# Cross-attention and mixture-of-experts block on one core: splitting of the context tile moved behind splitting of the normalised key on ScalarE and VectorE

## The chip, the cores and the metric

The kernel runs on one core of a Trainium2 chip. The metric is the device time of one execution in microseconds, lower is better. The core's engines each work through an instruction stream of their own in order, and wait for one another only through semaphores: TensorE (PE) for the products, VectorE (DVE), ScalarE (ACT), GpSimd (POOL), and SyncE (SP), whose queue issues the plain transfers.

## The reference

`x` is 4 batches of 512 rows of 512 numbers; `ctx` is 4 batches of 1601 rows of 512, of which 257 are image rows and 1344 are text rows. In short:

```python
h = layernorm(x)
q = rms_norm(h @ q_w.T + q_b) * norm_q_w                  # 16 heads of 32
k = rms_norm(txt @ k_w.T + k_b) * norm_k_w;      v = txt @ v_w.T + v_b
ki = rms_norm(img @ k_img_w.T + k_img_b) * norm_k_img_w;  vi = img @ v_img_w.T + v_img_b
x = x + (attention(q, k, v) + attention(q, ki, vi)) @ o_w.T + o_b
h = layernorm(x)
x = x + experts(h, top 4 of 32, capacity 80) + silu(h @ sg.T) * (h @ su.T) @ sd.T
```

## The kernel before

The program has two parts, attention and feed-forward. The attention part (the only one touched) goes through the 4 batches, called batch 0 to 3 here. Each batch has a **projection stage**, in which keys, values and queries are made, and an **attention stage**, in which scores, exponentials and weighted sums are made. For precision a fp32 operand is split into a high and a low fp16 half, and each product is made of three fp16 products (high·high, high·low, low·high), which is 12 matmuls of 128x512 for a tile of 128 rows.

The projection stage is written out by hand in `SLOTS` = 17 slots, i = 0 to 16. Thirteen of them (`KV_SLOT` = 0 to 7, 9, 11, 13, 15, 16) take one tile of 128 context rows and give its keys and values; the four others (`Q_SLOT` = 8, 10, 12, 14) take 128 rows of `x` and give queries. `KV_AT` maps a slot to its context tile. The two outputs of a slot are a key (or query) tile, which is normalised, split and turned, and a value tile.

For the key tile of slot i the work goes round four engines:

- ScalarE `ctx_high` (L496) copies the fp32 context tile `raw` to fp16, VectorE `ctx_low` (L636) makes the low half. TensorE's `key(i)` waits for the low half (semaphore `c_lo`) and makes the product (`product`, L903; `mixed`, L912, for the one tile that holds text and image rows).
- VectorE `key_raw(i)` (L653) takes the product out of PSUM and adds the bias. ScalarE `key_square(i)` (L514) sums the squares, GpSimd `key_scale(i)` (L435, L438) makes the reciprocal root, VectorE `key_norm(i)` (L666) scales.
- ScalarE `key_high(i)` (L509) and VectorE `key_low(i)` (L672) split the normalised tile. TensorE `turn_keys(i)` (L962) transposes both halves into one PSUM bank, and VectorE `key_store(i)` (L683) copies them out. The bank is shared: `turn_keys(i)` waits for `key_store(i-1)` (semaphore `k_out`).

Each engine has its own list of what it does in slot i. TensorE: `key(i)`, `turn_keys(i-2)`, the value product of slot i-1, and further work. ScalarE: `ctx_high` of slot i+1, `value_out` (L504, the value tile of slot i-2 out of PSUM), `key_high(i-1)`, `key_square(i)`. VectorE: `ctx_low` of slot i+1, `key_low(i-1)`, `key_raw(i)`, `key_store(i-2)`, `key_norm(i)`. SyncE loads the context tile of slot i+2 when the low half of the tile that had the same buffer is done.

Further work of the queries (`x_stats`, L688; `x_normed`, L693; `x_low`, L697) lies in the slots 3 to 12. In batches 1 to 3 the end of the batch before lies between as well: `spread` (L983) and `weigh` (L702 to L706) in slots 1 to 4, `out_high` (L527) and `out_low` (L711) in slots 2 to 5, output products in slots 6, 7, 10 and 11, then `out_rows` (L716), a layer norm (L721, L727), its split (L532, L732), transposes (`turn_out`, L1008) and `norm_store` (L537). In batch 0 the splitting of the weights lies there instead (L491, L631).

Of the kernel before, what the change touches and what calls it, by code (L numbers as in the profile page):

```python
# [50 lines left out]
KV_AT = {s: k for k, s in enumerate(KV_SLOT)}  # L51
# [105 lines left out]
def attention_program(nc, m, d, x1_dram, x2_dram, table, out, s_turned, s_xr):  # L157

    with ExitStack() as ctx:
# [97 lines left out]
        def upto(eng, sem, n):  # L257

            if n > 0:
                eng.wait_ge(sem, n)  # L260

        def slot(bb, i):
            return bb * SLOTS + i + 1

        def kvn(bb, k):
            return bb * KT + k + 1
# [4 lines left out]
        def gn(bb, g):  # L271
            return bb * NG + g + 1

        def step(bb, s):
            return bb * STEPS + s + 1
# [4 lines left out]
        def added(bb, g, a):  # L280

            return (bb * NG + g) * ADDS + a + 1 - PRODUCT_SUMS * (bb // B)
# [4 lines left out]
        def loads(bb, k):  # L287

            return bb * ((KT + 1) // 2 if k % 2 == 0 else KT // 2) + k // 2 + 1
# [4 lines left out]
        def out_batch(bb):  # L294

            return bb - (1 if bb >= B else 0)
# [191 lines left out]
        def _(act):  # L488
            def weight_high(p, w):
                act.wait_ge(s_w[w], 16 * (p + 1))  # L490
                act.activation(wts[:, w, 0, :], wstage[w], ACT.Copy, scale=WS).then_inc(w_hi, 1)  # L491

            def ctx_high(bb, k):
                act.wait_ge(s_raw[k % 2], 16 * loads(bb, k))
                upto(act, v_mm, kvn(bb, k) - 3 if k >= 3 else 0)
                act.copy(hl[k % 3][:, 0, :], raw[:, k % 2, :]).then_inc(c_hi, 1)  # L496

            def value_out(bb, k):
                act.wait_ge(v_mm, kvn(bb, k))
                if bb % B == 0 and k == 5:  # L500
                    act.wait_ge(w_lo, 6 * (bb // B) + 5)
                if bb == 0 and k == 9:
                    act.wait_ge(w_lo, 6)
                act.activation(vals[:, ORDER[k], :], ps[:, 2 + k % 2, :], ACT.Copy, scale=1.0 / WS).then_inc(v_out, 1)  # L504

            def key_high(bb, i):
                act.wait_ge(k_norm, slot(bb, i))
                upto(act, k_turn, slot(bb, i) - 2 if i >= 2 else 0)
                act.copy(stack[i % 2][:, 0, :], kraw[i % 2]).then_inc(k_hi, 1)  # L509

            def key_square(bb, i):
                act.wait_ge(k_raw, slot(bb, i))
                upto(act, k_var, slot(bb, i) - 2)
                act.activation(junk, kraw[i % 2], ACT.Square, accum_out=ssq[i % 2]).then_inc(k_sq, 1)  # L514

            def x_high(bb, j):
                act.wait_ge(x_norm, xn(bb, j))
                upto(act, x_turn, xn(bb, j) - 2 if j >= 2 else 0)
                act.copy(xs[j % 2][:, 0, :], xnorm).then_inc(x_hi, 1)

            def x_store(bb, j):
                act.wait_ge(x_turn, xn(bb, j))
                act.copy(xt[:, j, :], xturned).then_inc(x_out, 1)

            def out_high(q, g):
                act.wait_ge(a_at, gn(q, g))
                act.copy(attn[:, g, 0, :], nums[:, g, 0, :]).then_inc(a_hi, 1)  # L527
# [11 lines left out]
            def project(p, bb, b):  # L539
                q = out_batch(bb - 1) if b else None  # L540
                if bb > 0:
                    act.wait_ge(a_av, step(bb - 1, STEPS - 2))
                    if b > 0:
                        act.wait_ge(a_sum, added(bb - 1, NG - 1, ADDS - 2))
                        act.wait_ge(a_den, gn(bb - 1, NG - 2))
                    else:
                        act.wait_ge(a_den, gn(bb - 1, NG - 1))
                for i in range(SLOTS):
                    if i + 1 in KV_AT:
                        ctx_high(bb, KV_AT[i + 1])  # L550
                    if i >= 2 and i - 2 in KV_AT:
                        value_out(bb, KV_AT[i - 2])
                    if i >= 1:
                        key_high(bb, i - 1)
                    if b > 0 and 2 <= i < 2 + NG:
                        out_high(q, i - 2)
                    if i in (4, 6, 8, 10):
                        x_high(bb, (i - 4) // 2)
                    if b == 0 and i == 0:
                        weight_high(p, WK)  # L560
                    key_square(bb, i)
                    if b == 0 and i == 0:
                        weight_high(p, WV)
                    if b == 0 and i == 4:
                        weight_high(p, WQ)
                    if bb == 0 and i == 7:
                        weight_high(p, WO)
                    if i in (6, 8, 10, 12):
                        x_store(bb, (i - 6) // 2)
                    if b > 0 and i in NORM_SLOT:  # L570
                        norm_high(q, NORM_SLOT.index(i))
                    if b > 0 and i in TURN_SLOT:
                        norm_store(q, TURN_SLOT.index(i))
                value_out(bb, KT - 2)
                key_high(bb, SLOTS - 1)
                value_out(bb, KT - 1)
# [43 lines left out]
        def _(dve):  # L620
# [18 lines left out]
            def ctx_high(bb, k):  # L639
                dve.wait_ge(s_raw[k % 2], 16 * loads(bb, k))  # L640
                dve.tensor_copy(hl[k % 3][:, 0, :], raw[:, k % 2, :]).then_inc(c_hi, 1)
# [28 lines left out]
            def key_low(bb, i):  # L670
                dve.wait_ge(k_hi, slot(bb, i))
                dve.tensor_tensor(stack[i % 2][:, 1, :], kraw[i % 2], stack[i % 2][:, 0, :],  # L672
                                  ALU.subtract).then_inc(k_lo, 1)
# [66 lines left out]
            def project(p, bb, b):  # L740
                q = out_batch(bb - 1) if b else None
                for i in range(SLOTS):
                    if i + 1 in KV_AT:
                        ctx_low(bb, KV_AT[i + 1])
                    if i >= 1:
                        key_low(bb, i - 1)
                    if b == 0 and i == 0:
                        weight_low(p, WK)
                    if b > 0 and i in NORM_SLOT:
                        out_norm(q, NORM_SLOT.index(i))  # L750
                    if b > 0 and i in LOW_SLOT:
                        norm_low(q, LOW_SLOT.index(i))
                    if i in (3, 5, 7, 9):
                        x_stats(bb, (i - 3) // 2)
                    if i in (4, 6, 8, 10):
                        x_normed(bb, (i - 4) // 2)
                    if i in (5, 7, 9, 11):
                        x_low(bb, (i - 5) // 2)
                    if bb == 0:
                        if i == 0:  # L760
                            dve.wait_ge(s_vi, 32)
                        if i == 2:
                            dve.wait_ge(s_vt, 32)
                        if i == Q_SLOT[0]:
                            dve.wait_ge(s_vq, 32)
                    if i > 0 or b == 0:
                        key_raw(bb, i)
                    if b == 0 and i == 0:
                        weight_low(p, WV)
                    if i >= 2:  # L770
                        key_store(bb, i - 2)
                    if b > 0 and 1 <= i < 1 + NG:
                        weigh(q, i - 1)
                    if b > 0 and 2 <= i < 2 + NG:
                        out_low(q, i - 2)
                    if b > 0 and i - 1 in O_SLOT:
                        out_rows(q, O_SLOT.index(i - 1))
                        out_stats(q, O_SLOT.index(i - 1))
                    key_norm(bb, i)
                    if b == 0 and i == 4:  # L780
                        weight_low(p, WQ)
                    if bb == 0 and i == 7:
                        weight_low(p, WO)
                    if bb == 0 and i == 12:
                        dve.wait_ge(s_vo, 64)
                        dve.tensor_tensor(vbias, vb2[:, 0, :], vb2[:, 1, :], ALU.add).then_inc(s_const, 1)
                        dve.wait_ge(s_const, 5)
                key_store(bb, SLOTS - 2)
                key_low(bb, SLOTS - 1)
                key_store(bb, SLOTS - 1)  # L790
                if 0 < bb < B:
                    check_sums(b - 1)
# [1160 lines left out]
```

## Time and profile before

| | |
|---|---|
| time, median of 3 runs | 1296.94 us (1295.91 to 1297.56) |
| the profiled execution, its own time | 1295.91 us |
| its span, first to last instruction | 1294.1 us |
| TensorE busy | 1203.9 us, 93% of the span |
| VectorE busy | 865.9 us, 67% |
| ScalarE busy | 676.7 us, 52% |
| GpSimd busy | 186.6 us, 14% |

The span is 1.8 us shorter than the execution's own time. A projection stage takes some 100 us in batch 0 and some 117 us in each of the others, and the attention stages lie between them. The feed-forward part begins at about 926 us. Slots are not marked in the trace: which slot a row belongs to is found by counting the rows of one line within a batch (the eighteenth L666 is slot 16 in batches 1 to 3, where the mixed tile gives two rows).

### The profile page before, as it was taken

The page shows a single profiled execution, that of the slowest core. Times are in us where ns is not written, and L with a number is a line of the kernel's source. Part 1 is how long each engine was busy: PE and PEld are TensorE (multiplying, and loading weights), DVE is VectorE, ACT ScalarE, POOL GpSimd, SP SyncE. Part 2 cuts the span into 40 slices and gives each one's busy share as a digit, 9 for nine tenths or more (in the row PEclk, how much of TensorE's full clock was granted, in tenths as well). Part 3 has the DMA queues.
Part 4 walks back from the last instruction along what each step waited for, and adds up shares of the span by engine and source line. Part 5 has one row for each costly group of instructions (what it writes and reads, how often), then busy time and mean ns, then how long its engine had stood idle before and what let it go on. Part 6 is the DMA issues. An engine that isn't in the chain of part 4 may idle for free. (4 is left out here: it accounts for less than half of the span.)

```text
span 1294.1 us, 22341 instructions
## 1 busy us (share of the span) xinstructions
PE 1203.9 (93%) x9252; PEld 462.7 (36%) x9252; DVE 865.9 (67%) x1102; ACT 676.7 (52%) x944; POOL 186.6 (14%) x299
## 2 busy tenths in 40 slices
PE   5998999899899989989998998999799999999996
PEld 2543222355322234532223454222254434333332
DVE  6775888787588878758887885899658963122111
ACT  4546998345699924568993455899231111111121
POOL 0210000123000003300000230000120001333342
PEclk9999999899999989999999999999799999999999
DMA  8200000213100021210002123010561325999832
GB/s 301 85 25 18 2 2 2 90 33 108 41 2 2 2 85 39 90 58 2 2 2 82 36 95 139 2 34 2 200 261 66 123 82 201 364 309 304 262 68 30
DMA packets 38398, 117.95 MB, mean 91 GB/s; under 512 B 6544, under 2 KB 6800, under 8 KB 33040
## 3 DMA queue, kind: packets, MB, share of 16 engines
q1 hardware_dynamic: 33168, 105.60, 22.8%
q0 software_dynamic: 5120, 10.82, 4.6%
q8 instruction: 76, 1.25, 0.4%
q14 instruction: 34, 0.28, 0.1%
HBM read 95.67 MB, written 20.73 MB: 90 GB/s over the span
## 5 line engine op out<-in xcount | busy, mean ns | idle before, releaser
L597 ACT ACTIVATE work<-ps 128x1024 f32<-128x1024 f32 (+1 forms) x416 | 403.2, 1021 | 45.2 <-PE ps L1080 41.5
L1086 PE MATMUL ps<-work,vals 128*32 128x512 f32 (+2 forms) x1664 | 221.0, 603 | 0.9 <-ACT work L597 0.6
L903 PE MATMUL ps<-wts,work 128*128 128x512 f16 x864 | 203.7, 388 | 12.1 <-DVE work L636 12.1
L1080 PE MATMUL ps<-quer,keys 32*128 32x512 f16 x2496 | 171.9, 377 | 23.3 <-ACT work L597 9.3
L818 DVE TENSOR_TENSOR work<-work 128x2048 f32<-128x2048 f32 x64 | 146.6, 2291 | 6.0
L818 DVE TENSOR_TENSOR attn<-attn,work 128x2048 f32<-128x2048 f32 x62 | 142.0, 2291 | 5.2
L903 PEld LDWEIGHTS ps<-wts,work 128*128 128x128 f16 x864 | 83.7, 99 | 112.1 <-DVE work L636 14.8
L903 PE MATMUL ps<-wts,hl 128*128 128x512 f16 x480 | 111.9, 385 | 11.4 <-DVE hl L636 11.2
L1880 PE MATMUL ps<-wring,xgt 128*80 128x512 f32 x256 | 114.9, 592 | 0.0
L1080 PEld LDWEIGHTS ps<-quer,keys 32*128 32x128 f16 x2496 | 46.3, 92 | 191.6 <-ACT work L597 166.7
L1706 DVE COPY xgt<-ps 128x320 f32<-128x320 f32 x32 | 15.7, 492 | 138.4 <-PE ps L1871 138.4
L435 POOL TENSOR_SCALAR small<-small 128x1 f32<-128x1 f32 x68 | 13.7, 202 | 614.2 <-ACT work L514 614.2
L514 ACT ACTIVATE work<-work 128x512 f32<-128x512 f32 x68 | 42.9, 631 | 110.2 <-DVE work L653 110.2
L666 DVE SCALAR_TENSOR_TENSOR work<-work,small,vec 128x512 f32<-128x512 f32 (+1 forms) x72 | 63.6, 883 | 43.7 <-POOL small L438 43.6
L509 ACT CAST work<-work 128x512 f16<-128x512 f32 x68 | 42.1, 619 | 79.7 <-DVE work L666 79.7
L1453 ACT ACTIVATE yf<-ps,xg 80x512 f32<-80x512 f32 x32 | 21.9, 684 | 115.3 <-DMA out<-yf,idx 92.2
L1895 PE MATMUL ps<-wring,ht 128*80 128x512 f32 x128 | 62.2, 608 | 10.7 <-ACT ht L1448 8.9
L903 PEld LDWEIGHTS ps<-wts,hl 128*128 128x128 f16 x480 | 46.2, 99 | 68.1 <-issue 19.0
L802 DVE COPY nums<-ps 128x512 f32<-128x512 f32 x16 | 11.1, 692 | 81.0 <-PE ps L1086 81.0
L1086 PEld LDWEIGHTS ps<-work,vals 128*32 128x32 f32 (+2 forms) x1664 | 34.3, 107 | 85.7 <-issue 81.2
L1374 POOL DMA_INDIRECT out<-yf,idx x32 | 45.6, 1424 | 133.0 <-DMA out<-yf,idx 84.7
L1880 PEld LDWEIGHTS ps<-wring,xgt 128*80 128x80 f32 x256 | 38.4, 150 | 71.1 <-issue 70.9
(219 smaller groups left out, 1515.8 us busy)
## 6 DMA issues: line engine op xcount, KB each, us to landing
wring<-in_wx SPq DMA_DIRECT2D x32, 1536.0 KB, 8.9
raw<-in_ctx SPq DMA_DIRECT2D x52, 256.0 KB, 2.8
work<-in_x SPq DMA_DIRECT2D x4, 1024.0 KB, 5.6
table<-nums SPq DMA_DIRECT2D x16, 256.0 KB, 2.3
work<-in_x SPq DMA_DIRECT2D x12, 256.0 KB, 4.4
x<-work SPq DMA_DIRECT2D x12, 256.0 KB, 2.0
x2t_rows<-nums SPq DMA_DIRECT2D x12, 256.0 KB, 2.4
x2t<-x2t_rows SPq DMA_DIRECT2D x3, 1024.0 KB, 7.8
```

What stands on the lines that cost most here:

```text
L509: act.copy(stack[i % 2][:, 0, :], kraw[i % 2]).then_inc(k_hi, 1)
L514: act.activation(junk, kraw[i % 2], ACT.Square, accum_out=ssq[i % 2]).then_inc(k_sq, 1)
L597: act.activation(prob[0:rows, s % PROBS, 2 * half:2 * half + 2, :], ps[0:rows, 2 * pair:2 * pair + 2, :], ACT.Exp, scale=SCALE).then_inc(a ...
L666: ins = dve.scalar_tensor_tensor(kraw[i % 2][a:z, :], kraw[i % 2][a:z, :], rin[i % 2][a:z, :], vec[a:z, weight, :], ALU.mult, ALU.mult)
L818: dve.tensor_tensor(acc, acc, cur, ALU.add).then_inc(a_sum, 1)
L903: mm = pe.matmul(out, lhs(a, c)[:, cols], wts[:, w, z, c * D:(c + 1) * D], start=(k == 0), stop=(k == len(steps) - 1))
L1080: mm = pe.matmul(ps[:, 2 * pair + h % 2, :], k[h * HD:(h + 1) * HD, :], q[h * HD:(h + 1) * HD, :], start=(e == 0), stop=(e == len(terms) - 1))
L1086: return pe.matmul(ps[h * HD:(h + 1) * HD, NUM, :], vals[a:z, ORDER[n], g * P + h * HD:g * P + (h + 1) * HD], prob[a:z, s % PROBS, h, :], ...
L1374: pool.indirect_dma_start(out=out[:, :], out_offset=bass.IndirectOffsetOnAxis(ap=idx[:, n:n + 1], axis=0), in_=yf[n % 2][:, :], in_offset= ...
L1453: act.activation(yf[n % 2][:, :], ps[0:CAP, 2 + n % 2, :], ACT.Copy, scale=xg[n % GATHERS][:, D + n:D + n + 1]).then_inc(m_yf, 1)
L1880: mm = pe.matmul(ps[0:CAP, 7 if n % 2 == 0 else 0, :], xgt[n % 2][:, c, :], wring[n % RING][:, c * D:(c + 1) * D], start=(c == 0), stop=(c ...
L1895: mm = pe.matmul(ps[0:CAP, 2 + n % 2, :], ht[n % 2][:, c, :], wring[n % RING][:, (NC + c) * D:(NC + c + 1) * D], start=(c == 0), stop=(c = ...
```

## The change

Both engines' lists for a slot are put in another order. ScalarE does the high half of the context tile of slot i+1 after `value_out(i-2)`, `key_high(i-1)` and, in slots 2 to 5 of batches 1 to 3, `out_high(i-2)`, where it did it first. VectorE does the low half of that tile after `key_low(i-1)`, where it did it before. Nothing is added or taken away, no semaphore changes, and TensorE, GpSimd and SyncE keep their lists.

```diff
@@ ScalarE, project
                 for i in range(SLOTS):
-                    if i + 1 in KV_AT:
-                        ctx_high(bb, KV_AT[i + 1])
                     if i >= 2 and i - 2 in KV_AT:
                         value_out(bb, KV_AT[i - 2])
                     if i >= 1:
                         key_high(bb, i - 1)
                     if b > 0 and 2 <= i < 2 + NG:
                         out_high(q, i - 2)
+                    if i + 1 in KV_AT:
+                        ctx_high(bb, KV_AT[i + 1])
                     if i in (4, 6, 8, 10):
                         x_high(bb, (i - 4) // 2)
@@ VectorE, project
                 for i in range(SLOTS):
+                    if i >= 1:
+                        key_low(bb, i - 1)
                     if i + 1 in KV_AT:
                         ctx_low(bb, KV_AT[i + 1])
-                    if i >= 1:
-                        key_low(bb, i - 1)
                     if b == 0 and i == 0:
                         weight_low(p, WK)
```

## Rows read from the trace of the kernel before

**Rows 1.** Windows: the projection stage of batch 1, then of batch 0
```profile
core 0: us, PE busy (x) PEld busy (x) DVE busy (x) ACT busy (x) POOL busy (x), PEclk, DMA share, GB/s
224.00:341.00 117.00, 111.94 (x665) 55.15 (x665) 92.28 (x138) 49.31 (x96) 26.84 (x54) 0.97 0.23 75
...
10.00:107.00 97.00, 88.70 (x524) 43.99 (x524) 70.08 (x101) 47.73 (x85) 15.90 (x40) 0.98 0.33 114
```

**Rows 2.** Waits of TensorE over the whole span: total us, times, longest
```profile
PE ps L903 <- DVE work L636: 12.1, 3, 4.0
PE ps L962 <- DVE quer L683: 2.7, 4, 0.7
PE ps L962 <- DVE keys L683: 2.4, 2, 1.7
```

**Rows 3.** Timeline of batch 1, slots 14 to 16: start us, us, engine, line
```profile
328.82 0.75 DVE L666 SCALAR_TENSOR_TENSOR work<-work,small,vec 128x512 f32<-128x512 f32 x1 [1.11 <-POOL small L438]
...
329.49 0.69 DVE L636 TENSOR_TENSOR hl<-raw,hl 128x512 f16<-128x512 f32 x1
...
330.32 2.75 PE L903 MATMUL ps<-wts,hl 128*128 128x512 f16 x12
330.33 0.69 DVE L672 TENSOR_TENSOR work<-work 128x512 f16<-128x512 f32 x1 [0.15 <-ACT work L509]
330.94 0.68 DVE L653 SCALAR_TENSOR_TENSOR work<-ps,vec 128x512 f32<-128x512 f32 x1
...
333.33 0.75 DVE L666 SCALAR_TENSOR_TENSOR work<-work,small,vec 128x512 f32<-128x512 f32 x1 [1.11 <-POOL small L438]
...
334.76 0.69 DVE L672 TENSOR_TENSOR work<-work 128x512 f16<-128x512 f32 x1 [0.69 <-ACT work L509]
...
336.80 0.61 PE L962 MATMUL ps<-ident,work 128*128 128x128 f16 x8 [0.69 <-DVE quer L683]
```

**Rows 4.** Timeline of batch 1, slots 4 to 6
```profile
264.61 0.69 DVE L702 TENSOR_TENSOR nums<-nums,ps 128x512 f32<-128x512 f32 x1 [0.91 <-PE ps L983]
...
267.27 0.75 DVE L666 SCALAR_TENSOR_TENSOR work<-work,small,vec 128x512 f32<-128x512 f32 x1
...
267.93 0.69 DVE L636 TENSOR_TENSOR hl<-raw,hl 128x512 f16<-128x512 f32 x1
268.05 0.62 ACT L509 CAST work<-work 128x512 f16<-128x512 f32 x1 [3.18 <-DVE work L666]
268.57 0.62 ACT L527 CAST attn<-nums 128x512 f16<-128x512 f32 x1
...
268.70 0.69 DVE L672 TENSOR_TENSOR work<-work 128x512 f16<-128x512 f32 x1
...
270.03 2.75 PE L903 MATMUL ps<-wts,hl 128*128 128x512 f16 x12
```

**Rows 5.** Timeline: waits of TensorE in batch 0 and at the start of batch 1
```profile
75.08 0.61 PE L962 MATMUL ps<-ident,work 128*128 128x128 f16 x8 [1.71 <-DVE keys L683]
...
75.97 2.75 PE L903 MATMUL ps<-wts,work 128*128 128x512 f16 x12
...
100.84 2.75 PE L903 MATMUL ps<-wts,hl 128*128 128x512 f16 x12 [0.48 <-DVE hl L636]
...
233.88 0.63 DVE L636 TENSOR_TENSOR work<-raw,work 128x512 f16<-128x512 f32 x1
...
234.56 5.30 PE L903 MATMUL ps<-wts,work 128*128 128x512 f16 x12 [4.03 <-DVE work L636]
```

**Rows 6.** Timeline of batch 1, slot 1, on ScalarE and VectorE, and the transfers of the context
```profile
234.42 0.74 DVE L666 SCALAR_TENSOR_TENSOR work<-work,small,vec 128x512 f32<-128x512 f32 x1
...
238.14 0.62 ACT L496 CAST work<-raw 128x512 f16<-128x512 f32 x1 [7.80 <-DMA raw<-in_ctx]
...
238.67 0.61 ACT L509 CAST work<-work 128x512 f16<-128x512 f32 x1
...
raw<-in_ctx SPq DMA_DIRECT2D x52, 256.0 KB, 2.8
```

## The prediction

> **What bounds the kernel now.** I read the busy shares first, then busy time by stage, then TensorE's waits, then the timeline of one projection stage of each kind. TensorE is busy for 111.94 of 117.00 us in the projection stage of batch 1 and for 88.70 of 97.00 us in that of batch 0, at a granted clock of 0.97 and 0.98; VectorE is busy for 92.28 and 70.08 us, ScalarE for 49.31 and 47.73 [rows 1]. By shares alone TensorE has the stage and a new order on the two others costs nothing. The waits say less: once a stage runs, TensorE waits seldom, but where it does, it is mostly for VectorE: for a key store (L683) six times [rows 2], and 0.48 us for the last context tile of batch 0 [rows 5]. The timeline shows why. VectorE is not full, but it runs in a loop with a fixed length, and near the end of a stage this loop is as slow as TensorE. The slot from `key_norm(14)` (328.82) to `key_norm(15)` (333.33) takes 4.51 us, and the transpose that needs `key_store(14)` then waits 0.69 us [rows 3].
>
> **The loop, from the rows.** Let T be the start of `key_norm(i-1)` on VectorE. In slot 5 `key_high` starts at T + 0.78 (268.05 less 267.27) and `key_low` 0.65 later, at T + 1.43 (268.70) [rows 4]; in slot 16 it is T + 1.43 again (334.76 less 333.33), and the idle time of 0.69 before it is a wait for `key_high` [rows 3]. From `key_low` the next VectorE instruction follows 0.61 later (330.33 to 330.94), and from `key_raw(15)` to `key_norm(15)` it is 2.39 (330.94 to 333.33), which is the way over ScalarE's squares and GpSimd's root; VectorE only fills it [rows 3].
>
> **The change, part by part.** Nothing is added, so only places in the order have a price. Eleven context tiles in each batch are moved past a key split (slots 2 to 7, 9, 11, 13, 15, 16); for slot 1 no key split lies between, so the start of a stage and its wait of 4.03 us [rows 5] stay.
>
> *VectorE.* Before, `ctx_low` ran at T + 0.67 (329.49; 267.93), in the time in which VectorE waits for `key_high` anyway: it cost nothing [rows 3, 4]. Its cover was that wait. Now VectorE stands idle up to T + 1.43, does `key_low`, then `ctx_low` at T + 2.03, and `key_raw` comes at T + 2.64 where it came at T + 2.03. The loop is 0.6 us longer in every slot that has a context tile ahead.
>
> *ScalarE.* `ctx_high` now starts at T + 0.78 + 0.53 = T + 1.31 (the step from 268.05 to 268.57 is the 0.52 to 0.53 that a copy takes [rows 4]), so `ctx_low` could go at T + 1.96: covered by `key_low`. In slots 2 to 5 of batches 1 to 3 `out_high` lies between too, and `ctx_low` goes at T + 2.49. ScalarE itself has the time for it.
>
> *TensorE.* What is late next is `key(i+1)`, which waits for `ctx_low`: ready 0.68 after its start (233.88 to 234.56 at the head of the stage [rows 5]), so at T + 2.71 (T + 3.17 behind `out_high`), where it was T + 1.35. Behind `key(i+1)` in TensorE's order are the transposes, the value product and the output products, none of which can pass it. The margins are what decides. At slot 6 TensorE reached `key(6)` at 270.03 and the tile was ready at 268.61: 1.42 us of margin [rows 4]. At slot 16 it was 330.32 against 330.17, 0.15 us or less [rows 3]. In batch 0 it is negative already (the 0.48 us [rows 5]).
>
> *Transfers.* SyncE waits for `ctx_low` before it reloads the buffer, which comes up to 1.8 us later. A load lands in 2.8 us [rows 6] and is wanted a slot and more later, again 1.4 to 1.8 us later than before: covered.
>
> **The sum for batches 1 to 3.** I shift the rows of batch 1 slot by slot by these steps, always taking the later of what VectorE and TensorE allow. Slot 2: 1.2 us late on VectorE, taken up by its wait for `spread`. Slots 3 and 4: `key_norm(4)` is 0.92 us late, as the wait of 0.91 before `weigh(3)` is all that is taken up of 1.8 [rows 4]. Then `ctx_low` for slot 6 starts at 267.27 + 0.92 + 2.49 = 270.68, ready at 271.36: `key(6)` is 1.33 us late, the first stall. VectorE is 2.6 us late by `key_norm(6)`; it gets some back in slots 8, 9 and 13, where it had waited for TensorE's products, and TensorE loses another 1.0 us in four small waits (0.16, 0.50 and 0.16 at transposes that wait for the key store, 0.20 at `key(15)`): 2.35 us late. `key_norm(14)` stands at 331.86 (328.82 + 3.04), so `key(16)` can start at 331.86 + 2.71 = 334.57 where it started at 330.32: another 1.9 us, 4.26 together. The 0.69 us which TensorE waited before the transpose of slot 15 [rows 3] take some of it up: `key_store(14)` and that transpose are 3.55 us late, and so is the stage's end. The other two stages have the same waits in the trace (three of 4.0, and the fourth key-store wait is batch 0's [rows 2]). 3 x 3.55 = 10.65 us.
>
> **The sum for batch 0.** Here nothing of the batch before lies between and VectorE's loop is the slower one for nearly the whole stage: TensorE waits 1.71 us for `key_store(7)`, and 0.48 us for the last tile [rows 5]. Of eleven added steps of 0.6 two are covered, at slots 5 and 8, where VectorE had waited for a weight copy on ScalarE. 9 x 0.60 = 5.4 us.
>
> **Forecast.** 10.65 + 5.4 = 16.1 us on the profiled execution's own 1295.91, which is 1312.0. The median of the runs is 1.0 higher, so 1313.0 us, +1.24%. The attention stages and the feed-forward part are only shifted.
>
> Bounds of the sum. Low: if slots 3 to 6 lose nothing (the step behind `out_high` costs less than read, and the margin of 1.42 us holds), only slot 16's stall is left. `key_norm(14)` is then 0.6 us late, `key(16)` 1.8 us, and `key_store(14)` with the transpose behind it 1.2 us: 3.6 us for three batches, and with half of batch 0's 5.4 it is +6.3, 1303. High: all eleven steps of 0.61 reach the end in each batch, and 0.53 for each of four `out_high`: 8.8 x 3 + 6.7 = 33 us, the bound if none of VectorE's waits takes anything up. I take the middle walk, since each of its terms has a row.
>
> **Where a rule of the skill stands against the sum.** After the wait of 4.03 us twelve matmuls took 5.30 us, the lower clock level of 1.2 GHz; after the wait of 1.71 us they took 2.75 us, at 2.4 GHz [rows 5]. The Trainium skill, "TensorE: Matmul & The Clock Gate", section "A second HAM failure mode: psum-queue depth-cycling", says that short idle times between groups of matmuls, if frequent, can make the clock swing between its two levels. By that rule the new stalls would cost more than their own length. What that gives is the third rival below.
>
> **The rivals.**
>
> 1. *It hides* (within 0.2%, 1297): TensorE is the busiest engine, 95% of the stage [rows 1], and the 1.4 us at slot 6 would cover it. Against it: 0.15 us of margin at slot 16 [rows 3], and no margin in batch 0. It would need VectorE to run 1.2 us ahead at slot 14, and the 0.69 us that follow show it behind.
>
> 2. *Faster*: the key split is the critical one, and it now stands in front. It decides where `key_high` had waited for the context copy ahead of it. In slot 1 of batches 1 to 3 it did: `key_norm(0)` began at 234.42, and `key_high(0)` only at 238.67, behind a copy that waited 7.80 us for its transfer [rows 6]. There 3.5 us of delay go, for a transpose that TensorE does only behind the whole product of slot 2, so they are worth nothing. Elsewhere there is next to nothing to be had: in slot 15 `key_low` came at T + 1.51 (330.33 less 328.82 [rows 3]), 0.08 over the shortest. If late transfers were common it would win: up to all TensorE waits for key stores (2.7 + 2.4 us [rows 2]) and the 0.48, 5.6 us: 1291.3.
>
> 3. *The clock falls* after the longer stalls. Two stalls over 1.3 us in each of batches 1 to 3 and three in batch 0, each with twelve matmuls at 5.30 instead of 2.75: 9 x 2.55 = 23 us more, 1336. Against it: the longest computed stall is 2.0 us, close to the 1.71 that left the clock full, and half of the 4.03 that did not [rows 5].
>
> 4. *Small*: the low bound above, 1303, if VectorE takes up the delays in slots 3 to 13.
>
> **How the numbers follow.** Forecast walk (1308 to 1319): 0.66. Small, 1300 to 1308: 0.16. Above 1319, by fewer covers or by the clock: 0.09. Hidden: 0.05. Faster: 0.04. A range of 1303 to 1322 holds 0.8: it leaves out the first part of the small case, the clock, the hidden and the faster case. A measurement of this kernel can tell about 0.2% (2.6 us) from no change: slower 0.91, same 0.05, faster 0.04.
>
> **What would show it.** In the new trace `ctx_low` (L636) stands behind `key_low` (L672), and VectorE has an idle time of about 0.7 us, ended by ScalarE's L509, before `key_low` in nearly every slot. TensorE's waits for L636 grow from 3 long ones to these and about one of 1.3 us at slot 6 and one of 1.9 us at slot 16 per batch, and more in batch 0. The stage of batch 1 is some 3.5 us longer, that of batch 0 some 5.4 us, and the first key product of each stage still waits 4.0 us. It is wrong if VectorE's own waits (for `spread`, in slots 8, 9 and 13) take up more than I gave them, if the stalls of slots 6 and 16 do not both come, or if the granted clock falls within a stage.

## The result and the profile after

| | before | changed |
|---|---|---|
| time, median | 1297.25 us (4 runs, 1295.91 to 1299.38) | 1319.33 us (4 runs, 1315.83 to 1321.66) |
| ratio, 95% interval | | 1.0167 (1.0139 to 1.0194) |
| span of the profiled execution | 1294.1 us | 1319.3 us |
| its own time | 1295.91 us | 1321.05 us |

Slower by 1.7%, on the side that was forecast and inside the range of 1303 to 1322, but 6 us over the 1313. A second and a third measurement of the same kernel gave medians of 1313.14 and 1320.64 us. That these differ is part of the finding. The profiled execution, on which the lines below rest, took 25.1 us more than that of the kernel before.

The windows of the changed kernel for the stages of batch 1 and batch 0 answer to [rows 1]; they are 123 and 103 us long where those were 117 and 97.

```profile
core 0: us, PE busy (x) PEld busy (x) DVE busy (x) ACT busy (x) POOL busy (x), PEclk, DMA share, GB/s
229.00:352.00 123.00, 114.10 (x672) 55.49 (x675) 93.48 (x140) 49.32 (x96) 26.09 (x54) 0.96 0.21 71
10.00:113.00 103.00, 90.13 (x525) 43.51 (x526) 69.89 (x101) 48.02 (x86) 15.83 (x40) 0.98 0.30 107
```

No engine has more work: the counts of instructions are the same, and VectorE and ScalarE are as busy in microseconds as before. TensorE is busy for 8.3 us more (1212.2 for 1203.9) with the same 9252 matmuls, so some of them ran slower.

```profile
PE 1212.2 (92%) x9252; PEld 463.7 (35%) x9252; DVE 867.1 (66%) x1102; ACT 676.2 (51%) x944; POOL 184.2 (14%) x299
```

Most of the time went into waits. Three of them, over the whole span (total, times, longest), in the kernel before:

```profile
ACT work L509 <- DVE work L666: 79.7, 54, 4.5
DVE work L672 <- ACT work L509: 17.8, 23, 1.5
PE ps L903 <- DVE hl L636: 11.2, 2, 10.7
```

and the same three and two of [rows 2] in the changed kernel:

```profile
ACT work L509 <- DVE work L666: 105.2, 57, 4.9
DVE work L672 <- ACT work L509: 44.4, 62, 1.3
PE ps L903 <- DVE hl L636: 22.2, 9, 10.5
PE ps L903 <- DVE work L636: 14.8, 10, 4.0
PE ps L962 <- DVE keys L683: 6.0, 8, 1.7
```

`key_low` (L672) now waits for `key_high` in 62 of 68 slots, 0.72 us on average, where it had been 23. TensorE waits for a context tile 19 times where it had been 5. ScalarE's waits for the transfer of a context tile (L496) went from 23.6 to 7.1 us, three in either kernel, so the later reloads cost nothing. The timeline of TensorE in batch 0, the rows with a wait of over 0.2 us only, answers to [rows 5]:

```profile
70.94 2.75 PE L903 MATMUL ps<-wts,work 128*128 128x512 f16 x12 [1.11 <-DVE work L636]
78.42 0.61 PE L962 MATMUL ps<-ident,work 128*128 128x128 f16 x8 [1.69 <-DVE keys L683]
88.93 0.61 PE L962 MATMUL ps<-ident,work 128*128 128x128 f16 x8 [0.90 <-DVE keys L683]
102.29 2.75 PE L903 MATMUL ps<-wts,work 128*128 128x512 f16 x12 [0.64 <-DVE work L636]
107.32 2.75 PE L903 MATMUL ps<-wts,hl 128*128 128x512 f16 x12 [1.83 <-DVE hl L636]
```

and in batch 1, where the last row is the first score product, at which the stage ends:

```profile
240.27 5.15 PE L903 MATMUL ps<-wts,work 128*128 128x512 f16 x12 [4.03 <-DVE work L636]
276.59 2.75 PE L903 MATMUL ps<-wts,hl 128*128 128x512 f16 x12 [1.25 <-DVE hl L636]
305.84 0.61 PE L962 MATMUL ps<-ident,work 128*128 128x128 f16 x8 [0.50 <-DVE keys L683]
330.91 0.61 PE L962 MATMUL ps<-ident,work 128*128 128x128 f16 x8 [0.62 <-DVE keys L683]
334.74 2.75 PE L903 MATMUL ps<-wts,work 128*128 128x512 f16 x12 [0.18 <-DVE work L636]
340.37 4.44 PE L903 MATMUL ps<-wts,hl 128*128 128x512 f16 x12 [1.99 <-DVE hl L636]
351.66 0.83 PE L1080 MATMUL ps<-quer,keys 32*128 32x512 f16 x12 [0.33 <-ACT vals L504]
```

The forecast named these stalls one by one: 1.33 at slot 6, three of 0.16, 0.50 and 0.16 at transposes, 0.20 at slot 15, 1.9 at slot 16. The trace has 1.25, two at transposes (0.50 and 0.62), 0.18 and 1.99; the third at a transpose did not come. What the forecast did not have is the duration of the last product: 4.44 us where the same twelve matmuls had taken 2.75. The window from 340 to 345 us has a granted clock of 0.66:

```profile
340.00:345.00 5.00, 4.63 (x19) 1.99 (x20) 3.02 (x6) 2.24 (x4) 0.74 (x2) 0.66 0.32 103
```

### The profile page after: what moved, and what is told of

Same layout as the page of the kernel before. It is cut to its first block and busy times, and to the rows that moved or that the text cites. A ratio compares the mean times of both kernels' runs of the same rounds, so it can differ in the third digit from the quotient of the medians.

```text
span 1319.3 us, 22341 instructions
## 1 busy us (share of the span) xinstructions
PE 1212.2 (92%) x9252; PEld 463.7 (35%) x9252; DVE 867.1 (66%) x1102; ACT 676.2 (51%) x944; POOL 184.2 (14%) x299
## 3 DMA queue, kind: packets, MB, share of 16 engines
q8 instruction: 76, 1.25, 0.4%
## 5 line engine op out<-in xcount | busy, mean ns | idle before, releaser
L1080 PE MATMUL ps<-quer,keys 32*128 32x512 f16 x2496 | 171.9, 378 | 23.6 <-ACT work L597 9.3
L903 PE MATMUL ps<-wts,hl 128*128 128x512 f16 x480 | 117.2, 398 | 22.2 <-DVE hl L636 22.2
L666 DVE SCALAR_TENSOR_TENSOR work<-work,small,vec 128x512 f32<-128x512 f32 (+1 forms) x72 | 63.5, 883 | 43.5 <-POOL small L438 43.5
L672 DVE TENSOR_TENSOR work<-work 128x512 f16<-128x512 f32 x68 | 47.0, 692 | 44.5 <-ACT work L509 44.4
```

What stands on the lines that cost most here:

```text
L666: ins = dve.scalar_tensor_tensor(kraw[i % 2][a:z, :], kraw[i % 2][a:z, :], rin[i % 2][a:z, :], vec[a:z, weight, :], ALU.mult, ALU.mult)
L903: mm = pe.matmul(out, lhs(a, c)[:, cols], wts[:, w, z, c * D:(c + 1) * D], start=(k == 0), stop=(k == len(steps) - 1))
L1080: mm = pe.matmul(ps[:, 2 * pair + h % 2, :], k[h * HD:(h + 1) * HD, :], q[h * HD:(h + 1) * HD, :], start=(e == 0), stop=(e == len(terms) - 1))
```

## The experiments

There were twelve runs, each beside several executions of the kernel before, whose medians were 1296.2 to 1297.6 us. Ratios are to those. An edit that adds lines shifts the line numbers of its kernel by one to four. All diffs are against the kernel before, but for the first, which is against the changed kernel; `...` marks what is left out.

**ScalarE's list alone changed.** VectorE's list as in the kernel before.

```diff
@@ ScalarE, project: as in the change
@@ VectorE, project
+                    if i + 1 in KV_AT:
+                        ctx_low(bb, KV_AT[i + 1])
                     if i >= 1:
                         key_low(bb, i - 1)
-                    if i + 1 in KV_AT:
-                        ctx_low(bb, KV_AT[i + 1])
```

> Only ScalarE gets the new order; VectorE still wants the low half of the context tile before the low half of the key. Theory (VectorE's loop is what grew): VectorE now stands still until ScalarE has done the key's high half and the context's, so ctx_low starts at T + 1.96 (T + 2.49 behind out_high) and key_low only at T + 2.57, with T the start of key_norm. The loop grows by 1.15 us per context tile in place of 0.6, so the time is clearly above the changed kernel's 1319.3: about 1337 us. Rival (only the lateness of the context tile for TensorE counts): the tile is ready at T + 2.64, no later than with both lists changed, so the time is that of the changed kernel, 1319 us.

Measured 1339.56 us, ratio 1.0330 (1.0314 to 1.0347). The loop theory holds, 2.6 us over its figure, and the rival is out: counted from `key_norm` the context tile is ready no later than in the changed kernel, and yet 19 to 26 us more are lost than by its three medians. In slot 5 of batch 1 VectorE stands 1.73 us and then does both splits:

```profile
281.46 0.62 ACT L509 CAST work<-work 128x512 f16<-128x512 f32 x1 [2.70 <-DVE work L666]
281.98 0.61 ACT L527 CAST attn<-nums 128x512 f16<-128x512 f32 x1
282.50 0.61 ACT L496 CAST hl<-raw 128x512 f16<-128x512 f32 x1
283.15 0.69 DVE L636 TENSOR_TENSOR hl<-raw,hl 128x512 f16<-128x512 f32 x1 [1.73 <-ACT hl L496]
283.76 0.68 DVE L672 TENSOR_TENSOR work<-work 128x512 f16<-128x512 f32 x1
```

TensorE's seven waits of 2.19 to 2.51 us for a context tile in this execution bear on the clock: behind three of them (2.35, 2.50, 2.19) the twelve matmuls took 4.04 to 4.44 us, behind the four others (2.20, 2.51, 2.19, 2.50) 2.75 us.

**VectorE's list alone changed.** The mirror image of the edit above: ScalarE's list as before, VectorE's as in the change.

> Only VectorE gets the new order; ScalarE does the context's high half first, as before. Theory: the loop grows by the same 0.6 us per tile, since VectorE still waits for key_high before it may go on to ctx_low; only the 0.46 us behind out_high in slots 2 to 5 of batches 1 to 3 goes away. The stall at slot 6 shrinks from 1.25 us to about 0.25, the one at slot 16 stays about 2.0 with the fall of the clock behind it: 3 us less than the changed kernel, 1316 us. Rival (ScalarE's order is the cause, as its context copy now stands behind waits): back to the kernel before, 1297 us.

Measured 1312.22 us, ratio 1.0110 (1.0092 to 1.0129). The rival is out: VectorE's order alone brings most of the loss. It is 4 us below the expectation. In the trace no wait at slot 6 is left, where 0.25 us had been expected, and the clock did not fall at slot 16, although the wait there was a little longer than in the changed kernel:

```profile
338.63 2.75 PE L903 MATMUL ps<-wts,hl 128*128 128x512 f16 x12 [2.06 <-DVE hl L636]
...
348.23 0.83 PE L1080 MATMUL ps<-quer,keys 32*128 32x512 f16 x12 [0.22 <-ACT vals L504]
```

From the product of slot 16 to the first score product it is 9.60 us here and 11.29 in the changed kernel (340.37 to 351.66). The difference, 1.69 us, is that of the two products, so this is what a fall of the clock costs a stage.

**The change without slot 15.** In every batch, slot 15 keeps the order of before. It ran twice, the second time beside the changed kernel.

```diff
-                    if i + 1 in KV_AT:
+                    if i + 1 in KV_AT and i == 15:
                         ctx_high(bb, KV_AT[i + 1])
...
                         out_high(q, i - 2)
+                    if i + 1 in KV_AT and i != 15:
+                        ctx_high(bb, KV_AT[i + 1])
@@ and the same for ctx_low around key_low on VectorE
```

> The changed kernel, but in slot 15 of every batch both lists are as before, so that the tile for slot 16 comes 1.36 us earlier. Theory (the 1.99 us stall before the product of slot 16 lets the clock fall, which costs 2.2 us in each of batches 1 to 3 on top of the walk of the prediction): that stall falls to about 0.6 us, the twelve matmuls of slot 16 take 2.75 us and not 4.44, and the time is 8.7 us less than the changed kernel, 1310.6 us. Rival (the slow clock costs nothing, since VectorE's loop sets the end of the stage anyway): only 0.5 us per stage, 2.1 us in all, 1317.2 us.

Measured 1313.13 us, ratio 1.0127 (1.0109 to 1.0145), between the two figures and no verdict by itself: the changed kernel was not measured beside it. The trace had what was expected of it, 0.61 us of wait at slot 16 and the product at full clock, but a fall of the clock costs 1.69 us a stage (above) and not the 2.2 that the expectation went by.

```profile
338.51 2.75 PE L907 MATMUL ps<-wts,hl 128*128 128x512 f16 x12 [0.61 <-DVE hl L638]
344.98 0.61 PE L966 MATMUL ps<-ident,work 128*128 128x128 f16 x8 [0.69 <-DVE quer L685]
```

> The changed kernel with slot 15 as before, this time beside the changed kernel in the same call. Theory (the wait of 1.99 us before the product of slot 16 lets the clock fall in some executions, the wait of 0.61 us in none): 2 us less than the lowest executions of the changed kernel, and none of the executions near 1320; median 1311 us. Rival (restoring slot 15 saves nothing): the same times as the changed kernel, executions near 1320 included.

Measured 1311.97 us (1310.42 to 1313.22), ratio 1.0114 (1.0095 to 1.0133). The first half holds: no execution near 1320. That it is 2 us below the lowest executions of the changed kernel does not: the lowest of those was 1310.71. The rival is out, as four of the six executions of the changed kernel beside it took 1320.46 us or more. Of the nine executions with slot 15 as before, in both runs, none took over 1315.46 us.

**The changed kernel again**, unaltered, twice.

> The changed kernel again, beside the kernel before and the others of this call on the same chip. Theory: the walk's 16.1 us and the slow clock at slot 16 of batches 1 to 3 (about 6 us) are both there in every execution, since the same wait of 1.99 us comes in each: 1319 to 1320 us with a spread no wider than that of the kernel before. Rival (the slow clock is a matter of chance in each execution): some executions near 1313 us.

Measured 1313.14 us, ratio 1.0131 (1.0110 to 1.0152), six executions: 1310.03, 1311.10, 1312.82, 1313.46, 1319.42 and 1322.67 us, with mean granted clocks of 0.985, 0.986, 0.986, 0.983, 0.978 and 0.980. The theory fails, and the rival's pattern is there: four of the six are near 1313 us or below.

> The changed kernel for a third time. Theory: its executions spread from the walk's 1312 up to 1322 us with the number of stages whose slot-16 product runs at the lower clock, and the granted clock of an execution goes with its time; median anywhere between 1313 and 1320 us. Rival (it has one time, and the two medians of before differ by the chip's state): all executions within 2 us of each other.

Measured 1320.64 us, ratio 1.0168 (1.0132 to 1.0204): 1310.71 and 1313.81 us at a clock of 0.985, 1320.46 to 1326.01 at 0.976 to 0.981. The rival of one time for all is out. The median is 0.6 us over the 1313 to 1320 that were expected, and one execution is 4 us over the 1322. The three profiled executions of this kernel, all of them of 1320 to 1323 us, show a product of 4.44 us behind a wait of 1.98 or 1.99 at slot 16 in each of the batches 1 to 3. No execution of 1310 to 1314 us was profiled; that the product ran at full clock there is inferred from the mean clocks, and from the other kernels. The mean clock does not sort the executions strictly: in the first measurement one of 1315.83 us has 0.985, and in the second one of 1322.67 has more than one of 1319.42.

**The new order in slot 15 alone.**

```diff
-                    if i + 1 in KV_AT:
+                    if i + 1 in KV_AT and i != 15:
                         ctx_high(bb, KV_AT[i + 1])
...
+                    if i + 1 in KV_AT and i == 15:
+                        ctx_high(bb, KV_AT[i + 1])
@@ and the same for ctx_low around key_low on VectorE
```

> The kernel before, with the new order in slot 15 alone. Theory (the delay builds up over the slots): the product of slot 16 waits 1.2 to 1.3 us in batches 1 to 3 and 1.8 us in batch 0, but VectorE's loop is only 0.6 us late and the wait of 0.69 us before the next transposes takes up the rest: 0.6 us per stage, 2.4 us in all, 1299.7 us; the clock stays at its full level. Rival (the thin margin of slot 16 is the whole cause): 1.3 to 2 us of stall plus the fall of the clock in each stage, 12 us or more, 1309 us.

Measured 1300.18 us, ratio 1.0019 (1.0007 to 1.0031). As the theory has it. In batch 1 the product waits 1.44 us, and of the 0.69 us before the transposes of slot 15 [rows 3] nothing is left:

```profile
333.39 2.75 PE L907 MATMUL ps<-wts,hl 128*128 128x512 f16 x12 [1.44 <-DVE hl L638]
...
339.01 0.61 PE L966 MATMUL ps<-ident,work 128*128 128x128 f16 x8
```

**The new order in batch 0 alone** (the same edit with `b == 0` for `i == 15`).

> The new order in batch 0 alone, the order of before in batches 1 to 3. Theory (walk of the prediction, batch 0): 5.4 to 5.7 us more than the kernel before, 1303 us. Rival (a delay in one stage is taken up by the rest of the kernel): 1297 to 1299 us.

Measured 1301.35 us, ratio 1.0036 (1.0024 to 1.0048), 5.1 us by the medians and 4.7 by the ratio. Near the theory and above the rival. In its trace the first key product of batch 1 starts at 240.30, 5.7 us after that of the kernel before [rows 5].

**VectorE's loop made shorter.** `key_raw(i)` goes ahead of `key_low(i-1)`, into the time in which VectorE waits for `key_high`. It needs a wait of its own, for `key_low(i-2)` that has read the buffer. The waits of batch 0 for its bias rows, which stood ahead of `key_raw`, move up with it and are left out here.

```diff
             def key_raw(bb, i):
                 dve.wait_ge(k_mm, slot(bb, i))
+                upto(dve, k_lo, slot(bb, i) - 2)
...
                     if i + 1 in KV_AT:
                         ctx_low(bb, KV_AT[i + 1])
+                    if i >= 1:
+                        key_raw(bb, i)
                     if i >= 1:
                         key_low(bb, i - 1)
...
-                    if i > 0 or b == 0:
+                    if i == 0 and b == 0:
                         key_raw(bb, i)
```

> The kernel before, with VectorE's loop made shorter: in every slot key_raw(i) is done before key_low(i-1), in the time in which VectorE waits for key_high, so that the way over ScalarE and GpSimd to key_norm(i) starts 1.3 us earlier; the context split stays first. Theory (VectorE's loop of 4.4 us is what makes TensorE wait): the waits for key stores (5.1 us over the four stages) and the 0.48 us for the last context tile of batch 0 go away, 1292 us, 0.4% faster than the kernel before. Rival (TensorE is the bound of the stage and these waits are replaced by others, as key_low now comes behind a product that TensorE has not ended): 1297 us or more.

Measured 1301.66 us, ratio 1.0046 (1.0031 to 1.0060): slower, against the expectation. The waits at the end of the stages did go. Batch 0's stage ended 1.6 us earlier (first score product at 109.64 for 111.22), but a new wait came in each of the others, here in batch 1:

```profile
299.90 0.61 PE L965 MATMUL ps<-ident,work 128*128 128x128 f16 x8 [1.49 <-DVE keys L684]
```

VectorE in that stretch shows where its key store stands, behind four pieces of layer norm work, all of which now come after a `key_raw` that has to wait for TensorE:

```profile
295.41 0.69 DVE L654 SCALAR_TENSOR_TENSOR work<-ps,vec 128x512 f32<-128x512 f32 x1 [0.90 <-PE ps L906]
296.02 0.68 DVE L673 TENSOR_TENSOR work<-work 128x512 f16<-128x512 f32 x1
296.62 0.54 DVE L728 TENSOR_SCALAR nums<-work,small 128x512 f32<-128x512 f32 x1
297.07 0.69 DVE L733 TENSOR_TENSOR nums<-nums 128x512 f16<-128x512 f32 x1
297.67 0.69 DVE L689 BATCH_NORM_STATS2 small<-work 128x6 f32<-128x512 f32 x1
298.39 0.18 DVE L690 BATCH_NORM_AGGREGATE small<-small 128x2 f32<-128x6 f32 x1
298.49 0.66 DVE L698 TENSOR_TENSOR work<-work 128x512 f16<-128x512 f32 x1
299.07 0.68 DVE L684 COPY keys<-ps 128x1024 f16<-128x1024 f16 x1
```

This makes the stages of batches 1 to 3 no shorter, which is the rival's mechanism. It does not make them 5 us longer. The span of the profiled execution is 6.2 us longer than before, and 4.9 of that lie in three of the four attention stages, 1.6 to 1.7 us each, which met the lower clock near their start. In batch 1 eight matmuls took 1.94 us that took 1.06 in the kernel before:

```profile
345.84 1.94 PE L1089 MATMUL ps<-work,vals 128*32 128x512 f32 x8
```

That the other executions lost their time in the same place is not shown.

**The shorter loop with the change on top.**

> The same shorter loop with the change on top: VectorE does key_raw(i), key_low(i-1), then ctx_low of slot i+1, and ScalarE has the changed order. Theory (the change costs what it adds to VectorE's loop, and with a loop that has over 1 us of room it costs nearly nothing): within 3 us of the shorter loop in the old order, 1294 us, and over 20 us less than the changed kernel. Rival (the late context tile itself is what TensorE waits for): the stalls before the products of slots 6 and 16 stay, with the slow clock behind the latter, and the time stays near 1315 us.

Measured 1308.49 us, ratio 1.0094 (1.0081 to 1.0108). With room in the loop the change costs 6.8 us by the medians where it costs 17 to 24. Neither figure was met. The 6.8 flatter it: in this profiled execution no attention stage met the lower clock, and in the projection stages alone the change costs 10.2 us, 4.1 in batch 0 and 2.0 in each of the others. The late tile is a part of what stays: TensorE still waits for it 0.38 us at slot 6 and 1.18 us at slot 16.

**The key store ahead too.** On VectorE `key_store(i-2)` goes ahead of the layer norm work and the weight splits of the slot, and on ScalarE `key_square(i)` ahead of `x_high`.

```diff
@@ VectorE, besides key_raw ahead as above
                     if i >= 1:
                         key_low(bb, i - 1)
+                    if i >= 2:
+                        key_store(bb, i - 2)
                     if b == 0 and i == 0:
                         weight_low(p, WK)
...
-                    if i >= 2:
-                        key_store(bb, i - 2)
@@ ScalarE
                         out_high(q, i - 2)
-                    if i in (4, 6, 8, 10):
-                        x_high(bb, (i - 4) // 2)
                     if b == 0 and i == 0:
                         weight_high(p, WK)
                     key_square(bb, i)
+                    if i in (4, 6, 8, 10):
+                        x_high(bb, (i - 4) // 2)
```

> The kernel with key_raw ahead of key_low, and in VectorE's list key_store(i-2) besides ahead of the layer norm work and the weight splits of the slot, and in ScalarE's list key_square(i) ahead of x_high. In the trace of the kernel with key_raw ahead alone one wait was left in each stage: 1.42 to 1.49 us at the transpose that needs key_store(7), which stood on VectorE behind four pieces of layer norm work. Theory: that wait goes, 1.5 us less in each of four stages, so 6 us less than the kernel with key_raw ahead: 1296 us, or 1291 us if the slow clock that it met at the head of two attention stages does not come. Rival: VectorE has no room in slots 8 to 12 (its work there is 9.7 us in two slots), and the wait only moves to the next item, 1301 us.

Measured 1293.92 us (12 executions, 1292.65 to 1298.68), ratio 0.9979 (0.9969 to 0.9990). It beats the kernel before by 0.2%, lies between the theory's two figures, and its rival of 1301 us is out. What it gains lies in batch 0, whose stage ends 3.1 us earlier than in the kernel before; in each of the other stages it is 0.2 us. There the wait for the key store is gone, and a smaller one is left in its place, for `x_low`:

```profile
298.35 0.62 PE L974 MATMUL ps<-ident,work 128*128 128x128 f16 x8 [0.95 <-DVE work L698]
```

**The same with the change on top.**

> The fastest version so far (key_raw and key_store ahead) with the change on top. Theory (two costs: the length of VectorE's loop, and the place of the context tile relative to key_norm): the first is covered there, the second stays, as the tile for slot 16 still comes 1.4 to 2 us later against a loop that ends the stage; as with key_raw ahead alone (6.8 us), 5 to 7 us more than the 1293.9 of this version: 1300 us. Rival (with the key store ahead all is covered): 1294 to 1296 us.

Measured 1308.41 us, ratio 1.0080 (1.0060 to 1.0100). The change costs 14.5 us here (the two versions were not measured side by side), more than twice what was expected, and is far from covered. In batch 1 TensorE waits 0.36 us for the tile of slot 2, 0.38 at slot 6 and 1.18 at slot 16, in batch 0 four times 0.86 to 1.63 us. These waits come to about 10 us over the four batches. By the table below the projection stages are 15 us longer, 7.4 of them in batch 0; what the rest is was not taken apart.

**One measure for all.** The head of a projection stage blurs such a comparison: behind the same wait of 4.03 us the first product took 5.30, 5.25 and 4.18 us in the three stages of the kernel before. From the second `key_norm` of a stage (L666) to its first score product the figures repeat, here from 244.10 to 340.78 in batch 1 of the kernel before and from 249.25 to 351.66 in the changed one:

```profile
244.10 0.75 DVE L666 SCALAR_TENSOR_TENSOR work<-work,small,vec 128x512 f32<-128x512 f32 x1
```

```profile
249.25 0.75 DVE L666 SCALAR_TENSOR_TENSOR work<-work,small,vec 128x512 f32<-128x512 f32 x1
```

| profiled execution | batch 0: first score product at, us | batches 1, 2, 3: second `key_norm` to first score product, us |
|---|---|---|
| before | 111.22 | 96.68, 96.68, 96.68 |
| changed | 116.92 | 102.41, 102.50, 102.41 |
| ScalarE's list alone | 122.30 | 106.88, 106.06, 105.95 |
| VectorE's list alone | 116.51 | 99.51, 99.60, 99.50 |
| slot 15 as before (first run) | 117.16 | 100.19, 100.28, 100.17 |
| slot 15 alone | 111.81 | 97.18, 97.18, 97.18 |
| shorter loop | 109.64 | 97.29, 97.29, 97.28 |
| shorter loop, changed | 113.71 | 99.32, 99.32, 99.34 |
| store ahead | 108.17 | 96.51, 96.50, 96.50 |
| store ahead, changed | 115.60 | 99.13, 99.04, 98.87 |

## Why the prediction was right, and where it missed

The direction, the range and the mechanism on VectorE came as forecast, and one step did not, the clock. The prediction's own marks show the miss: a granted clock that falls within a stage was one of its signs of being wrong, and 1319.33 us lies just inside its case above 1319, which had a chance of 0.09. The range had been set to leave the fall of the clock out. That the median is in it all the same is luck: the fall cost less than a quarter of what had been put on it.

- **A place in the order was the whole price.** Right. The busy times of VectorE and ScalarE did not move, `ctx_low` cost nothing where it was, and in its new place VectorE waits for `key_high` and then does it: batch 1, slot 15 of the changed kernel has 337.49, 338.93 and 339.54, which is T, T + 1.44 and T + 2.05 for the T + 1.43 and T + 2.03 of the prediction.

```profile
337.49 0.75 DVE L666 SCALAR_TENSOR_TENSOR work<-work,small,vec 128x512 f32<-128x512 f32 x1 [1.10 <-POOL small L438]
...
338.93 0.69 DVE L672 TENSOR_TENSOR work<-work 128x512 f16<-128x512 f32 x1 [0.68 <-ACT work L509]
339.54 0.68 DVE L636 TENSOR_TENSOR hl<-raw,hl 128x512 f16<-128x512 f32 x1
```

- **The loop and the lateness of the tile.** That the length of the loop has a price is shown: the longer loop (ScalarE's list alone) cost 19 us or more on top with the tile no later, and slot 15 alone, where no delay had built up, cost 2.6 us. That the loop is all of it is not: with room in the loop the change still costs 2.0 to 2.6 us in each of batches 1 to 3, where it cost 4.0 without the slow product (below), and 4.1 and 7.4 us in batch 0, where it cost 5.7. The walk treated the two as one chain, which was enough for its sum.

- **ScalarE's `out_high` as a second delay in slots 2 to 5.** Right: with ScalarE's list as before, the wait at slot 6 is gone. In the traces its price is 1.2 us for each of batches 1 to 3 (102.41 less the slow product's 1.69, less 99.51), 3.6 us together. The medians do not resolve it: 1312.22 us lies among the lower executions of the changed kernel.

- **Batch 0: nine steps of 0.6.** Right, step by step. The rows of `key_norm` in batch 0 of the two kernels move apart by 0.59 to 0.60 us nine times, and not in slots 5 and 8, the two that the prediction had put down as covered. The stage ended 5.7 us later for 5.4, as 0.38 us were there before the first `key_norm`; batch 0 alone measured +5.1.

- **Batches 1 to 3: 3.55 us each.** Close, but for the clock. In the profiled execution batch 1 takes 351.66 - 240.27 = 111.39 us from its first waiting product to the first score product, and before it took 106.22:

```profile
340.78 0.83 PE L1080 MATMUL ps<-quer,keys 32*128 32x512 f16 x12 [0.21 <-ACT vals L504]
```

  That is 5.17 us more, and 6.07 and 6.91 in batches 2 and 3. By the table, without the heads, it is 5.73, 5.82 and 5.73. The slow product is 1.69 of each (4.44 less 2.75), which leaves 4.04 to 4.13 for the 3.55 of the walk. The 0.69 us that TensorE had waited before the transpose of slot 15 [rows 3] are taken up as the prediction had it: that wait is gone, with the product of slot 16 at the lower clock as well as at the full one (slot 15 alone).

  The 25.1 us of the profiled execution are then 5.7 in batch 0, 12.2 for the order in batches 1 to 3, 5.1 for the three slow products, 0.9 for the heads of these stages, and 1.2 in the feed-forward part, which the change does not touch and which in the other profiles was 0.8 us shorter to 3.3 us longer than before.

- **The step that missed: the clock.** The prediction took a wait of 2.0 us as near enough to the 1.71 that had left the clock full, gave all that lies above 1319, the falling clock with it, a chance of 0.09, and put nothing for it into the sum. At 1.98 and 1.99 us the clock fell in all nine stages 1 to 3 of the three profiled executions. It did not at 2.06 us in the three stages of the kernel with VectorE's list alone, at 1.83 and 1.84 in batch 0 of the changed kernel, nor at four of the seven longer waits with ScalarE's list alone. Where it falls it adds 1.69 us, 5.1 us in an execution. The profiled execution is 9.0 us over the 1312.0 that the sum gave for it: 5.1 are the slow products, 1.9 the walk's shortfall, and 2.1 the heads and the feed-forward part. The walk's 1312 to 1313 us lies among the lower executions of the changed kernel: six of its 17, the profiled ones included, took 1310.03 to 1313.81 us, and eleven 1315.83 to 1326.01. Slow products alone, at 5.1 us, do not span that. The traces show two more places where the clock varied from execution to execution: the heads of the stages (twelve matmuls in 4.08 to 5.30 us behind the same wait of 4.03) and the start of an attention stage (1.5 to 1.7 us, met in five of the fourteen profiles). The rival that priced the fall at 23 us had the mechanism and four and a half times its size: it took nine stalls at 2.55 us each, and there are three, at 1.69.

  Single stalls half as long as the 4.03 us of [rows 5] were followed by the lower level, some of them and not others, and the 1.25 us at slot 6 never were. The rule that the prediction weighed, in "A second HAM failure mode: psum-queue depth-cycling" of the Trainium skill's "TensorE: Matmul & The Clock Gate", ties a swinging clock to short idle times between groups of matmuls that come often enough. The trace agrees in that idle times well under 4.03 us can do it.

  Behind the same wait of 4.03 us twelve matmuls took 5.30, 5.25 and 4.18 us within one execution of the kernel before. The same page of the Trainium skill, section "What's actually happening", says that how many matmuls run slow at a kernel's start varies from run to run with the phase of the clock's monitor. These rows agree with a part played by chance; that the phase is what decides here, no run shows.

- **Rivals.** "It hides" and "faster" are out by the first table. Of "small" and the forecast the sums of stalls decide for the forecast: the waits ahead of slot 16 took 2.55 us in batch 1 (1.25, 0.50, 0.62 and 0.18), not nothing.

## What to carry to other kernels

The share of busy time (TensorE 95%, VectorE 79% of the stage) did not say that VectorE's order was free to change. What did was the fixed length of the loop through four engines, from one `key_norm` to the next, and the margin with which each tile reached TensorE. An instruction that fills a wait costs nothing, and up to all of its length when it is moved behind that wait: in batch 0 nine of eleven such moves cost their 0.6 us. Before giving a price to a new stall of TensorE, compare it with the longest stall in the trace that left the clock full, and where it is longer, put the slow clock into the range as a case of its own. Compare stages from a point behind their slow head.

## What the runs showed of the hardware

A wait of TensorE of 1.98 to 1.99 us was followed by a product at the lower clock (4.44 us for 2.75) in all nine such places of the changed kernel's three profiles. One of 2.06 us in another kernel was not, three times of three, and of seven waits of 2.19 to 2.51 us in a third kernel three were. A slow stretch does not follow from the length of a wait alone.

One and the same program took 1310.03 to 1326.01 us, while the kernel before, beside it, took 1294.78 to 1300.96. The clock is a part of the wider spread, by the mean granted clocks of 0.986 down to 0.976; how large a part is not shown, as none of the faster executions has a profile.
